# Weight tiles in pairs: one exponential and one mask over two PSUM banks

## The edit

The four score banks become two PSUM tensors of two banks. `exps` and `weights` take two tiles in one operation and are counted in pairs. `high_weights` takes tiles 0 and 1 of each group of four in one operation and tile 2 alone. TensorE issues the scores of two tiles in each even slot, AHEAD falls from 3 to 2, and the exponential of a pair is issued in the same even slot as its scores. `LAG` and `RING` are as before. The branch for roundings on VectorE, which had no tiles, is taken out.

```diff
@@ -39,7 +39,7 @@
 SHIFT = 44.0
 CAP = 2 * SHIFT
 
-AHEAD = 3
+AHEAD = 2
 LAG = 4
 RING = 6
 GROUP, SPLIT = 4, 3
@@ -128,9 +128,12 @@
         def sb(name, shape, dt=F32, scope=ctx):
             return scope.enter_context(nc.sbuf_tensor(name, shape, dt))
 
-        bank = [ctx.enter_context(nc.psum_tensor(f"bank{i}", [P, 512], F32)) for i in range(8)]
+        pairs = [ctx.enter_context(nc.psum_tensor(f"pair{i}", [P, 2, 512], F32)) for i in range(2)]
+        bank = [pairs[i // 2][:, i % 2, :] for i in range(4)]
+        bank += [ctx.enter_context(nc.psum_tensor(f"bank{i}", [P, 512], F32)) for i in range(4, 8)]
         k = {
             "bank": bank,
+            "pairs": pairs,
             "h": sb("h", [P, NT, D]),
             "normal": sb("normal", [P, NT, D]),
             "ident": sb("ident", [P, P]),
@@ -802,7 +805,7 @@
 
 
     bank, h, ident = k["bank"], k["h"], k["ident"]
-    Z = bank[0:4]
+    Z, ZZ = bank[0:4], k["pairs"]
     KV, SC, X, Y = bank[4:8]
     SC16, Y16 = SC[:].bitcast(F16), Y[:].bitcast(BF16)
     RUNS, NCAND = candidates()
@@ -814,8 +817,6 @@
 
     PART_AT = ((11, 13), (19, 25), (26, 27), (29, 30))
     SCORES_AT = 28
-    VECTOR_HIGH = ()
-
     ATT = [dict(sim=9 + 4 * it, peak=10 + 4 * it, exp=12 + 4 * it, turn=13 + 4 * it, copy=14 + 4 * it, out=15 + 4 * it,
                 add=16 + 4 * it) for it in range(TT)]
     with ExitStack() as c:
@@ -890,14 +891,14 @@
 
             return g // JT * PER_TURN + splits(g % JT)
 
+        def high_before(g):
+
+            n, jp = tile_at(g)
+            return (n * QUADS + jp // GROUP) * 2 + (1 if jp % GROUP >= 2 else 0)
+
         def high_ready(eng, g):
 
-            n, jp = tile_at(g)
-            on_vector = len([x for x in VECTOR_HIGH if x < jp])
-            if jp in VECTOR_HIGH:
-                eng.wait_ge(s["vhigh"], n * len(VECTOR_HIGH) + on_vector + 1)
-            else:
-                eng.wait_ge(s["whigh"], n * (PER_TURN - len(VECTOR_HIGH)) + splits(jp) - on_vector + 1)
+            eng.wait_ge(s["whigh"], high_before(g) + 1)
 
         def table_split_before(hd, jp):
 
@@ -1010,10 +1011,12 @@
                 n, jp = tile_at(g)
                 if jp % (JT // 2) == 0:
                     pe.wait_ge(s["pieces"], 2 * n + 2 * jp // JT + 1)
-                if g >= 4:
-                    pe.wait_ge(s["weight"], g - 3)
-                T.matmul(Z[jp % 4][:], sel[:, jp // (JT // 4) % 2, jp % (JT // 4), :], pieces[:, n % 2, jp // (JT // 4), :],
-                         start=True, stop=True).then_inc(s["zready"], 1)
+                if g >= 4 and g % 2 == 0:
+                    pe.wait_ge(s["weight"], g // 2 - 1)
+                last = T.matmul(Z[jp % 4][:], sel[:, jp // (JT // 4) % 2, jp % (JT // 4), :], pieces[:, n % 2, jp // (JT // 4), :],
+                                start=True, stop=True)
+                if g % 2:
+                    last.then_inc(s["zready"], 1)
 
             def product(g, part):
 
@@ -1035,7 +1038,7 @@
                         high_ready(pe, g)
                         T.matmul(KV[:], thigh[:, hd % 2, at, :], whigh[:, r, :], start=first, stop=False)
                     else:
-                        pe.wait_ge(s["weight"], g + 1)
+                        pe.wait_ge(s["weight"], g // 2 + 1)
                         T.matmul(KV[:], table[:, hd % 2, jp, :], wt[:, r, :], start=first, stop=end).then_inc(s["product"], 1)
                 elif part == 1 and split(jp):
                     T.matmul(KV[:], tlow[:, hd % 2, at, :], whigh[:, r, :], start=False, stop=False)
@@ -1170,8 +1173,8 @@
                             for it, at in enumerate(ATT):
                                 if jp == at["out"] and i <= it:
                                     att_out(m, it, i)
-                        if i == 0 and g + AHEAD < N * JT:
-                            pair_scores(g + AHEAD)
+                        if i < 2 and g % 2 == 0 and g + AHEAD + i < N * JT:
+                            pair_scores(g + AHEAD + i)
                         if i > 0 and g >= LAG:
                             product(g - LAG, i - 1)
             for g in range(N * JT - LAG, N * JT):
@@ -1223,16 +1226,17 @@
                 act.wait_ge(s["abturned"], 2 * n + r + 1)
                 A.activation(pieces[:, n % 2, 2 * r:2 * r + 2, :].rearrange("p b t -> p (b t)"), SC16, ACT.Copy).then_inc(s["pieces"], 1)
 
-            def exps(g):
-
-                act.wait_ge(s["zready"], g + 1)
-                if g >= 4:
-                    act.wait_ge(s["weight"], g - 3)
-                A.activation(ew[:, g % 4, :], Z[g % 4][:], ACT.Exp).then_inc(s["exp"], 1)
-
-            def high_weights(g):
-                act.wait_ge(s["weight"], g + 1)
-                A.activation(whigh[:, g % RING, :], wt[:, g % RING, :], ACT.Copy).then_inc(s["whigh"], 1)
+            def exps(u):
+
+                act.wait_ge(s["zready"], u + 1)
+                if u >= 2:
+                    act.wait_ge(s["weight"], u - 1)
+                A.activation(ew[:, u % 2 * 2:u % 2 * 2 + 2, :], ZZ[u % 2][:], ACT.Exp).then_inc(s["exp"], 1)
+
+            def high_weights(g, n):
+                act.wait_ge(s["weight"], g // 2 + 1)
+                at = slice(g % RING, g % RING + n)
+                A.activation(whigh[:, at, :], wt[:, at, :], ACT.Copy).then_inc(s["whigh"], 1)
 
             def copy_query(n):
 
@@ -1279,8 +1283,7 @@
             sums(0)
             high(0)
             copy_pieces(0, 0)
-            for g in range(AHEAD - 1):
-                exps(g)
+            exps(0)
             copy_pieces(0, 1)
             copy_scores(1)
             for n in range(N):
@@ -1306,12 +1309,12 @@
                             high(n + 1)
                         if jp in (25, 27):
                             copy_pieces(n + 1, (jp - 25) // 2)
-                    if g + AHEAD - 1 < N * JT:
-                        exps(g + AHEAD - 1)
+                    if g % 2 == 0 and g + AHEAD < N * JT:
+                        exps((g + AHEAD) // 2)
                     if jp == LAG and m >= 0:
                         copy_kv(m)
-                    if split(jp) and jp not in VECTOR_HIGH:
-                        high_weights(g)
+                    if jp % 2:
+                        high_weights(g - 1, 2 if split(jp) else 1)
             zr_copy(N - 1)
             copy_kv(N - 1)
             for it in reversed(range(TT)):
@@ -1416,17 +1419,14 @@
                 ch.after(done["zsum"])
                 V.reciprocal(zi[:, n % 2, :], zsum[:]).then_inc(s["zinv"], 1)
 
-            def weights(g):
-
-                e.wait_ge(s["exp"], g + 1)
-                if g >= RING:
-                    e.wait_ge(s["product"], g - RING + 1)
-                V.scalar_tensor_tensor(wt[:, g % RING, :], Z[g % 4][:], -SHIFT, ew[:, g % 4, :], ALU.is_ge,
+            def weights(u):
+
+                e.wait_ge(s["exp"], u + 1)
+                if 2 * u >= RING:
+                    e.wait_ge(s["product"], 2 * u + 2 - RING)
+                at = slice(2 * u % RING, 2 * u % RING + 2)
+                V.scalar_tensor_tensor(wt[:, at, :], ZZ[u % 2][:], -SHIFT, ew[:, u % 2 * 2:u % 2 * 2 + 2, :], ALU.is_ge,
                                        ALU.mult).then_inc(s["weight"], 1)
-
-            def high_weights(g):
-                e.wait_ge(s["weight"], g + 1)
-                V.tensor_copy(whigh[:, g % RING, :], wt[:, g % RING, :]).then_inc(s["vhigh"], 1)
 
             def scale_keys(m):
 
@@ -1477,7 +1477,6 @@
             for at in sorted(STEPS):
                 for step, i in STEPS[at]:
                     step(0, i)
-            weights(0)
             for n in range(N):
                 m, ahead = n - 1, n + 1 < N
                 for jp in range(JT):
@@ -1500,10 +1499,8 @@
                                 table_high(n // B + 1, n % B * PARTS + i)
                             if jp == low_at:
                                 table_low(n // B + 1, n % B * PARTS + i)
-                    if n * JT + jp + 1 < N * JT:
-                        weights(n * JT + jp + 1)
-                    if jp in VECTOR_HIGH:
-                        high_weights(n * JT + jp)
+                    if jp % 2 == 0:
+                        weights((n * JT + jp) // 2)
             scale_keys(N - 1)
             scale_values(N - 1)
             for it in reversed(range(TT)):
```

## The computation

```python
scores, idx = jax.lax.top_k(sim, 16)                      # of 64 keys, twice
score = (scores[0][..., :, None] + scores[1][..., None, :]).reshape(b, n, HEADS, 256)
final_scores, pk_idx = jax.lax.top_k(score, 16)
final_scores = jax.nn.softmax(final_scores, axis=-1)
k = jnp.einsum('bnhk,bnhkd->bnhd', kv_scores, keys_table[ind])
v = jnp.einsum('bnhk,bnhkd->bnhd', kv_scores, values_table[ind])
...
attn = jax.nn.softmax(jnp.where(causal, sim, neg), axis=-1)
out = jnp.einsum('bhij,bjhd->bhid', attn, v)
return out.reshape(b, n, HEADS * DIM) @ Wo
```

## Baseline

| | before |
|---|---|
| median of 3 runs | 827.34 us |
| profiled execution | 828.54 us |
| its span (slowest core, core 6) | 826.7 us, 14323 instructions |
| spans of the 8 cores | 820.1 to 826.7 us |
| TensorE matmul busy | 770.2 us, 93% |
| VectorE busy | 711.6 us, 86% |
| ScalarE busy | 658.0 us, 80% |
| GpSimd busy | 606.9 us, 73% |

### Its profile

The page is one execution under the profiler, slowest core; times in us unless marked ns, Lnnn a source line. Parts: engine busy times, 40 slices in busy tenths (PEclk is TensorE's granted clock), DMA queues, the critical chain, the costliest instruction groups (busy, mean ns, idle before and its releaser), DMA issues. The chain is left out here.

```text
span 826.7 us, 14323 instructions; the slowest of 8 cores (820.1 to 826.7 us)
## 1 busy us (share of the span) xinstructions
PE 770.2 (93%) x4136; PEld 532.3 (64%) x4136; DVE 711.6 (86%) x2026; ACT 658.0 (80%) x1332; POOL 606.9 (73%) x698
## 2 busy tenths in 40 slices
PE   7497799999999999999999999999999999998886
PEld 6345555667676767676766676767676767676565
DVE  7957688999999999999998999999999997755546
ACT  7232489899988999998988999989899999975541
POOL 0735398979898889888888888888888888873410
PEclk6658899999999999999999999999999999999989
DMA  8200000002001100200020002000200000000000
GB/s 224 89 1 2 0 1 1 0 24 80 2 1 55 49 0 2 99 6 1 2 103 1 2 1 102 1 1 2 103 1 1 1 1 1 2 1 1 1 1 13
DMA packets 4519, 20.21 MB, mean 24 GB/s; under 512 B 2207, under 2 KB 2790, under 8 KB 3386
## 3 DMA queue, kind: packets, MB, share of 16 engines
q1 hardware_dynamic: 4442, 19.30, 6.9%
HBM read 19.04 MB, written 0.26 MB: 23 GB/s over the span
## 5 line engine op out<-in xcount | busy, mean ns | idle before, releaser
L962 POOL TENSOR_TENSOR k_wlow<-k_w,k_whigh 128x512 fp32r<-128x512 f32 x384 | 494.7, 1311 | 87.0 <-ACT k_whigh L1235 86.6
L1424 DVE SCALAR_TENSOR_TENSOR k_w<-bank,k_ew 128x512 f32<-128x512 f32 x512 | 345.0, 679 | 23.1 <-PE bank L1044 13.9
L1231 ACT ACTIVATE k_ew<-bank 128x512 f32<-128x512 f32 x512 | 298.3, 596 | 9.9 <-PE bank L1015 7.2
L1235 ACT ACTIVATE k_whigh<-k_w 128x512 fp32r<-128x512 f32 x384 | 242.5, 631 | 43.7 <-DVE k_w L1424 41.0
L1036 PE MATMUL bank<-k_whigh,k_thigh 128*128 128x512 f32 x384 | 216.0, 563 | 3.9 <-ACT k_kvs L1247 3.6
L1015 PE MATMUL bank<-k_pieces,k_sel 128*128 128x512 f16 x512 | 197.7, 387 | 10.2 <-DVE k_w L1424 9.1
L1044 PE MATMUL bank<-k_wlow,k_thigh 128*128 128x512 f32 x384 | 155.0, 404 | 0.2 <-POOL k_wlow L962 0.2
L1041 PE MATMUL bank<-k_whigh,k_tlow 128*128 128x512 f32 x384 | 154.2, 402 | 0.0
L1039 PE MATMUL bank<-k_w,k_table 128*128 128x512 f32 x256 | 133.3, 602 | 0.0
L1015 PEld LDWEIGHTS bank<-k_pieces,k_sel 128*128 128x128 f16 x512 | 53.9, 106 | 94.7 <-issue 46.6
L1036 PEld LDWEIGHTS bank<-k_whigh,k_thigh 128*128 128x128 f32 x384 | 75.0, 195 | 26.5 <-issue 16.6
(11 more groups left out here) (300 smaller groups left out, 1129.8 us busy)
## 6 DMA issues: line engine op xcount, KB each, us to landing
k_table<-in_table SPq DMA_DIRECT2D x8, 2048.0 KB, 8.8
k_sel<-in_pair_sel SPq DMA_DIRECT2D x1, 512.0 KB
wtab<-in_w_tables SPq DMA_DIRECT2D x1, 288.0 KB, 2.8
bxcx<-in_ssm_bc SPq DMA_DIRECT2D x1, 256.0 KB, 2.8
wk<-in_wq_pk_keys SPq DMA_DIRECT2D x1, 256.0 KB, 5.4
out<-h SPq DMA_DIRECT2D x2, 128.0 KB, 2.0
e_w<-in_w SPq DMA_DIRECT2D x1, 130.0 KB
wq<-in_wq SPq DMA_DIRECT2D x1, 128.0 KB
```

What stands on the lines that cost most here:

```text
L962: G.tensor_tensor(wlow[:, r, :], wt[:, r, :], whigh[:, r, :].bitcast(F32), ALU.subtract).then_inc(s["wlow"], 1)
L1231: A.activation(ew[:, g % 4, :], Z[g % 4][:], ACT.Exp).then_inc(s["exp"], 1)
L1235: A.activation(whigh[:, g % RING, :], wt[:, g % RING, :], ACT.Copy).then_inc(s["whigh"], 1)
L1424: V.scalar_tensor_tensor(wt[:, g % RING, :], Z[g % 4][:], -SHIFT, ew[:, g % 4, :], ALU.is_ge, ALU.mult).then_inc(s["weight"], 1)
```

## Timing with the edit

The kernel now needs 7.0% more time.

| | before | after |
|---|---|---|
| median of 4 runs each, side by side | 827.82 us | 886.27 us |
| ratio | | 1.0704, 95% interval 1.0687 to 1.0721 |
| span of the profiled execution | 826.7 us | 883.3 us |
| instructions | 14323 | 13176 |
| stretch of the 16 turns in the profiled execution | 648.0 us | 708.3 us |

The account below looks back on a forecast made before the run. The prediction took TensorE to bound the 16 turns. From 827.3 us it added 17 for the copy and 4 for the ring and took off 6 for shorter waits: 842 us, range 828 to 857.

Parts of the forecast that it names:

- TensorE bounds the turns, and at most 16 us can come back: In the 16 turns: TensorE's records fill 631.9 of 648 us, so at most some 16 us of its idle time can return.
- What the pairs save on each operation, about 0.17 us, and so 2 to 4 us a turn on ScalarE and on VectorE: Joined operations on ScalarE and VectorE: a pair saves about 0.17 us of fixed part, 2 to 4 us a turn on each.
- Shorter waits give TensorE 6 us back: In the turns: ScalarE and VectorE don't set the pace, but shorter waits of TensorE bring 6 us back.
- The copy of the old sum behind the exponential, 17 us: Tile 4 of each turn: the copy stands behind the pair's exponential; TensorE's stall grows about 1.15 us, 17 us in 15 turns.
- The weights' ring of six, given back by twos, makes pairs late: 4 us more: VectorE's weights: it starts a pair later against the products, a late pair has about 0.5 us less slack; 4 us lost.
- The other side, half of the long stop hidden behind the waits of the rest of the turn: Other engines catch up during tile 4's stop, later waits vanish, ending at 822 us; chance 0.16 of faster by over 0.2%.

## Afterwards

### Why the prediction was wrong

The main cause of the loss: with pairs, the exponential of a pair is issued in the slot in which its scores are made. ScalarE works in order, so it stands waiting for TensorE, 94.1 us in a launch instead of 7.2, and every job queued behind is late for TensorE, which bounds the turns. Of the 58.5 us, 20.5 came back when the copy of the old sum was put ahead of the exponential (865.7 us), and 16.9 more when four other small jobs were put ahead too (848.9 us). The same lead taken from the kernel before, with single tiles everywhere, costs 34.5 us (862.3 us), near the 37.4 us of the two, and in the same stretches of a turn: the products of tiles 31 to 1 take 0.89 us longer, 19 to 21 1.00 and 21 to 23 0.48 (1.48, 0.81 and 0.31 in the kernel after). The other 21 us lie mostly between the products of tiles 9 and 13, which keep their old pace with single tiles; they take the pairs, and through which of the paired operations is open.

- *TensorE bounds the turns, and at most 16 us can come back.* The first half is borne out: VectorE and ScalarE work 38 and 26 us less and nothing of it reached the time. The 16 us were not put to a test.
- *What the pairs save on each operation, about 0.17 us, and so 2 to 4 us a turn on ScalarE and on VectorE.* Right for the length of the records: the exponential 0.17 us a pair, the mask 0.14 us. In busy time VectorE gained 2.4 us a turn and ScalarE 1.6, where its shorter records add up to 3.9: single operations overlap, and from start to start two exponentials in a full queue take twice 0.48 us and a pair 0.92. The Trainium skill, VectorE: DVE Perf Modes, section The TRN2 errata, has a fixed part of 120 cycles for VectorE and 172 for ScalarE from PSUM to SBUF; by its clocks that is an estimate of 0.125 and 0.143 us saved, a little under the 0.14 and 0.17 us of the records here.
- *Shorter waits give TensorE 6 us back.* Not seen in the sum: the clearest shorter stretch is the one between the products of tiles 27 and 29, 1.98 us instead of 2.30 (and it is 1.81 with single tiles and the exponential ahead, so it doesn't take pairs), and the idle time of TensorE rose by 38 us.
- *The copy of the old sum behind the exponential, 17 us.* Right in mechanism and nearly in size. Two score matmuls, exponential and copy were put at 2.25 us (the terms give 2.21) and took 2.19. TensorE's idle time at the first product of a turn rose from 0.53 to 1.60 us in the turns compared and from 3.6 to 24.0 us in a launch, and the run with the copy first gained 20.5 us.
- *The weights' ring of six, given back by twos, makes pairs late: 4 us more.* This is the step that failed, in cause and in size. Everything outside the copy was put at 4 lost and 6 gained, and it was 38 us lost. The ring was not the reason: with a ring of eight VectorE's 55 us of waiting for products vanished and the time stayed (884.1 us). The prediction had found the one job behind the exponential that showed a stall in the old trace, and didn't go on to ask what else stands behind that exponential in ScalarE's queue. Four more did, 16.9 us in all: the row of inverse sums, the high part of the next turn's 16-bit pieces and the two copies of the turned pieces. The high part, through VectorE's remainder, holds up TensorE's turning of the pieces: the stretch from tile 19's product to tile 21's grew from 2.91 to 3.72 us, and with the four jobs first it is 3.09.
- *The other side, half of the long stop hidden behind the waits of the rest of the turn.* It didn't show: with the copy's stop taken away the whole 20.5 us came back.

The last 21 us are not settled. The traces place most of them: 1.1 us a turn between the products of tiles 11 and 13 and 0.4 us between 9 and 11, in the kernel after and alike with the copy first, with a ring of eight and with four more jobs first. They don't come from the lost lead alone: in the kernel of single tiles without it these stretches take 2.72 and 2.21 us, as before the change (2.73 and 2.18). Before those stalls the rounding of tile 8 ends 2.36 us after the first product of tile 4, which TensorE does in slot 8 (0.96 before the change, 1.18 with single tiles and no lead), GpSimd's candidates after 5.6 us (4.3 and 4.5), and VectorE idles 1.3 us a turn for them. That this chain is their cause is only argued. With roundings of one tile (895.1 us) and masks and exponentials in pairs it got 0.3 us shorter, and the stall hardly moved (1.97 to 1.88 us from tile 11's product to tile 12's). With scores a slot earlier and a ring of eight, ScalarE waits little, but TensorE waits 28.6 us for masks and the time is 859.6 us: so the four score banks, freed two at a time, may have a share of their own, whose size stays open. No run had more than four score banks.

The Trainium skill, Perfetto Trace Analysis, section Optimizing Scalar/DVE Operations, says that larger operations can improve throughput if the engine is saturated, and that where these engines are not saturated but cause bubbles on others, breaking instructions up may let work be done sooner. The outcome agrees with it: VectorE was busy for 594.6 us and ScalarE for 589.2 of 648, neither was full, and with their work joined TensorE's idle time went from 16 to 54 us. But 37.4 of the 58.5 us came from the order of the work and not from its size, and breaking up one operation of the joined chain alone made it slower: 926.0 us with single masks and 895.1 with single roundings, against 865.7.

### What to carry to other kernels

When operations are joined, the join takes away lead as well as fixed cost: look up in which step each engine issues the joined operation and in which step its input is made, and list everything behind it in that engine's queue, not only the job that already shows a stall. Put the jobs that feed the bounding engine ahead of an operation that has to wait: here that order alone was worth 37 us of 886. A long wait on an engine off the critical path proves nothing by itself: 55 us of VectorE's waiting for products were removed for no gain, and other waits took their place. And read what a join saves from start to start of instructions in a full queue, not from the length of their records.

### What the runs showed of the hardware

One operation of ScalarE or VectorE can take two neighbouring PSUM banks, and its record is shorter than two single ones: 1.024 us against twice 0.596, and 1.217 against twice 0.679. In the trace of the kernel with pairs ScalarE's copy of 1024 16-bit elements out of one bank took 1.030 us, so the second bank cost nothing that shows. Most of that saving is overlap that single operations have too: from start to start it is 0.92 us against twice 0.48, and 1.13 against twice 0.60. A mixed chain was the surprise: with exponentials and roundings in pairs and masks single the kernel took 926.0 us, slower than with all in pairs (865.7 us, copy first) or all single (827.8 us).
